# A fused image-text layer on Trainium2: patch rows of three images per embedding group, one row order, a feed-forward block that lags further

## The edit

Only the first two pairs are still embedded pair by pair. The other twelve images are embedded in four groups of three images (111 rows), two groups in iteration 0 and two in iteration 1; their normalised rows go to a tile `tokn` and are then copied by DMA to partitions 0 to 36 of each image. Iterations 2 and later hold no embedding. Every image has the same row order, so one causal mask and one store per image suffice. The bias of the embedding is added on PE by a seventh matmul with the identity, in place of an addition on DVE. The FFN lags more: both images of pair i - 1 are done in iteration i, and the last projection of image (i - 2, 1) too; what is left over runs behind the last iteration. ACT instead of DVE copies the transposed FFN input `fxT` out of PSUM. All engines' programs are reordered accordingly; iteration 0 and iteration 1 are now unrolled. The core of the diff:

```diff
+GROUP = 3
+TRIPLE = GROUP * IMG
+WHOLE = 2
+TILES = WHOLE + 2 * (PAIRS - WHOLE) // GROUP
...
-        pat = sb("pat", [P, PK, ROWS])
-        emb = sb("emb", [P, E])
+        pat = sb("pat", [P, WHOLE, PK, ROWS])
+        pat3 = sb("pat3", [P, TILES - WHOLE, PK, TRIPLE])
+        tokn = sb("tokn", [P, TILES, E])
...
+        EMB_PS = (M1[:, 0:E], U_ps[:, 0:E], U_ps[:, 0:E], G_ps[:, 0:E], M1[:, 0:E], M1[:, 0:E])
+        WSUM_PS = G_ps[:, 0:3]
...
+        LAST_BANKS = ((M0, M1), (G_ps, U_ps))
+
...
+            def load_patches(t):
+                if t < WHOLE:
+                    sp.dma_start(pat[:, t], patches[t]).then_inc(ld_pat[t], 16)
+                    return
+                for m, n in enumerate(tile_images(t)):
+                    at = n % 2 * B_AT
+                    sp.dma_start(pat3[:, t - WHOLE, :, m * IMG:(m + 1) * IMG], patches[n // 2][:, :, at:at + IMG])\
+                        .then_inc(ld_pat[t], 16)
+
...
+            def place_tokens(t):
+                sp.wait_ge(s_tok, t + 1 - WHOLE)
+                if t != WHOLE:
+                    sp.wait_ge(ld_tok, tokens_landed(t - 1))
+                for m, n in enumerate(tile_images(t)):
+                    sp.dma_start(h[0:IMG, n], tokn[m * IMG:(m + 1) * IMG, t]).then_inc(ld_tok, 16)
+
+            def store(n):
+                sp.wait_ge(s_res, n + 1)
+                sp.dma_start(out[n], res[0:T, n % 2]).then_inc(stored[n % 2], 16)
 
...
+            load_ffn(wg_f, w_gateT, EK)
+            load_ffn(wu_f, w_upT, EK)
+            load_ffn(wd_f, w_downT, IK)
+            load_patches(WHOLE)
+            load_patches(WHOLE + 1)
+            for m in range(GROUP):
+                sp.dma_start(rows3[m * IMG:(m + 1) * IMG], tok_rows[0:IMG, 0:2]).then_inc(ld_row3, 16)
+            sp.dma_start(rows[ROWS:TRIPLE, 2:4], tok_rows[0:TRIPLE - ROWS, 2:4]).then_inc(ld_row3, 16)
+            sp.dma_start(h[IMG:T, 2:BATCH], txt[2:BATCH].rearrange("n t e -> t n e")).then_inc(ld_txt, 16)
+            for t in range(WHOLE + 2, TILES):
+                load_patches(t)
+            for t in range(WHOLE, TILES):
+                place_tokens(t)
+            for n in range(BATCH):
+                store(n)
+            sp.wait_ge(ld_tok, tokens_landed(TILES - 1))
+            for x in range(2):
+                sp.wait_ge(stored[x], PAIRS * 16)
 
...
+            def evac_fxT(i, x):
+                act.wait_ge(s_fxT_ps, i * 2 + x + 1)
+                act.copy(fxT[:, x].rearrange("p k t -> p (k t)"), ints(G_ps)[:, 0:EK * T]).then_inc(s_fxT, 1)
+
...
-            def embed_stats(i):
-                dve.wait_ge(s_emb_ps, i + 1)
-                dve.tensor_tensor(emb[0:ROWS], emb_ps[0:ROWS], tokbias[0:ROWS], ALU.add).then_inc(s_emb, 1)
-                dve.wait_ge(ld_row, N_ROW)
-                dve.wait_ge(s_emb, i + 1)
-                dve.bn_stats(e_st[0:ROWS], emb[0:ROWS]).then_inc(s_est, 1)
-                dve.wait_ge(ld_row, N_ROW)
-                dve.wait_ge(s_est, i + 1)
-                dve.bn_aggr(e_mv[0:ROWS], e_st[0:ROWS]).then_inc(s_emv, 1)
-                dve.wait_ge(s_emv, i + 1)
-                dve.scalar_tensor_tensor(embn[0:ROWS], emb[0:ROWS], e_mv[0:ROWS, 0:1], gam[0:ROWS],
+            def embed_stats(t):
+                r = tile_rows(t)
+                dve.wait_ge(s_emb_ps, t + 1)
+                dve.bn_stats(e_st[0:r], EMB_PS[t][0:r]).then_inc(s_est, 1)
+                dve.wait_ge(s_est, t + 1)
+                dve.bn_aggr(e_mv[0:r], e_st[0:r]).then_inc(s_emv, 1)
+                dve.wait_ge(s_emv, t + 1)
+                dve.scalar_tensor_tensor(embn[0:r], EMB_PS[t][0:r], e_mv[0:r, 0:1], gam[0:r],
                                          ALU.subtract, ALU.mult).then_inc(s_embn, 1)
 
-            def embed_norm(i):
-                dve.wait_ge(s_ers, i + 1)
-                dve.wait_ge(s_embn, i + 1)
-                for x, at in ((0, 0), (1, B_AT)):
-                    dve.scalar_tensor_tensor(hrow(i, x, at, at + IMG), embn[at:at + IMG], e_rs[at:at + IMG],
-                                             bet[at:at + IMG], ALU.mult, ALU.add).then_inc(s_h[x], 1)
-
...
+            def embed_norm(t):
+                dve.wait_ge(s_ers, t + 1)
+                dve.wait_ge(s_embn, t + 1)
+                if t < WHOLE:
+                    for x, at in ((0, 0), (1, B_AT)):
+                        embed_rows(h[0:IMG, t * 2 + x], at, at + IMG, s_h[x])
+                else:
+                    embed_rows(tokn[0:TRIPLE, t], 0, TRIPLE, s_tok)
+
...
-            def evac_fxT(i, x):
-                dve.wait_ge(s_fxT_ps, i * 2 + x + 1)
-                dve.tensor_copy(fxT[:, x].rearrange("p k t -> p (k t)"), ints(G_ps)[:, 0:EK * T]).then_inc(s_fxT, 1)
 
...
+            end = PAIRS - 1
+            attn_out(end, 1)
+            hidden_int(end - 1, 1)
+            ln2_stats(end, 1)
+            ln2_aggr(end, 1)
+            centre(end, 1)
+            input_max(end, 1)
+            gate(end, 0, 0, END_BANKS)
+            input_step(end, 1)
+            input_inverse(end, 1)
+            input_round(end, 1)
+            input_int(end, 1)
+            up(end, 0, 0, END_BANKS)
+            ffn_out(end - 1, 1)
+            gate(end, 0, 1, END_BANKS)
+            up(end, 0, 1, END_BANKS)
+            gate(end, 1, 0, LAST_BANKS)
+            hidden_max(end, 0)
+            up(end, 1, 0, LAST_BANKS)
+            gate(end, 1, 1, LAST_BANKS)
+            up(end, 1, 1, LAST_BANKS)
+            hidden_scale(end, 0)
+            hidden_max(end, 1)
+            hidden_scale(end, 1)
+            hidden_int(end, 0)
+            hidden_int(end, 1)
+            ffn_out(end, 0, S_ps[:, 1])
+            ffn_out(end, 1)
 
...
+            def embed(t):
+                r = tile_rows(t)
+                if t < WHOLE:
+                    pe.wait_ge(ld_pat[t], 16)
+                    bias = tokbias
+                else:
+                    pe.wait_ge(ld_pat[t], GROUP * 16)
+                    pe.wait_ge(set_dve, 2)
+                    bias = rows3[:, 0]
+                if t == 2 or t == 5:
+                    pe.wait_ge(s_embn, t)
+                if t == 3:
+                    pe.wait_ge(wscale, 1)
+                if t == 4:
+                    pe.wait_ge(s_y, 2)
+                tile = pat[:, t] if t < WHOLE else pat3[:, t - WHOLE]
+                for k in range(PK):
+                    pe.matmul(EMB_PS[t][0:r], tile[:, k], w_emb[:, k], start=k == 0, stop=False)
+                if t == 0:
+                    pe.wait_ge(ld_ident, N_IDENT)
+                    pe.wait_ge(set_dve, 1)
+                pe.matmul(EMB_PS[t][0:r], ident[0:r, 0:r], bias[0:r], start=False, stop=True).then_inc(s_emb_ps, 1)
+
...
             def iteration(i, last=False):
-                ffn = i is not 0
+                first, second = i is 0, i is 1
+                if first:
+                    pe.wait_ge(set_pool, 9)
+                    pe.wait_ge(ld_const, N_CONST)
                 scores(i, 0)
-                if ffn:
-                    transpose_y(i - 1, 1)
-                project_v(i)
-                if not last:
-                    embed(i + 1)
-                if not ffn:
-                    pe.wait_ge(wabs, 3)
-                    pe.matmul(U_ps[:, 0:3], ones[:], w_abs[:, 0:3], start=True, stop=True).then_inc(wsum, 1)
+                if first:
+                    embed(1)
+                if not (first or second):
+                    transpose_hid(i - 2, 1)
+                if not first:
+                    project_v(i)
+                if second:
+                    embed(4)
+                    pe.wait_ge(wternary, 1)
+                if not first:
+                    gate(i - 1, 0, 0)
+                if not (first or second):
+                    down(i - 2, 1)
                 scores_T(i, 0)
                 transpose_max(i, 0)
-                if ffn:
-                    transpose_hid(i - 1, 0)
-                add_max_mask(i, 0)
-                if ffn:
-                    down(i - 1, 0)
-                    transpose_fx(i - 1, 1)
-                    gate(i - 1, 1, 0)
+                if second:
+                    pe.wait_ge(wternary, 2)
+                if not first:
+                    up(i - 1, 0, 0)
+                    gate(i - 1, 0, 1)
+                add_max_mask(i, 0, 0)
+                if not first:
+                    up(i - 1, 0, 1)
+                add_max_mask(i, 0, 1)
+                if first:
+                    pe.wait_ge(s_nmT, 1)
+                    project_v(i)
+                    pe.wait_ge(wabs, 3)
+                    pe.matmul(WSUM_PS, ones[:], w_abs[:, 0:3], start=True, stop=True).then_inc(wsum, 1)
+                if second:
+                    embed(5)
                 values(i, 0)
-                if ffn:
-                    up(i - 1, 1, 0)
-                    gate(i - 1, 1, 1)
-                transpose_y(i, 0, last)
-                if ffn:
-                    up(i - 1, 1, 1)
 
                 scores(i, 1)
```

(73 more changed lines are left out.)

## The computation

```python
h = norm(concat(cls, patches(x) @ W + b) + pos) * gamma + beta   # 37 rows, E = 256
h = concat([h, txt], axis=1)                                       # 114 rows
h = h + attention(norm(h))     # 16 heads of 16, causal softmax, folded low-rank weights
z = norm(h)
def bitlinear(x, w): return act_quant(x) @ weight_quant(w).T
#   act_quant: round(x * 127 / max|x| of the row), scaled back
#   weight_quant: round(w / mean|w|) clipped to -1..1, scaled back
out = h + bitlinear(silu(bitlinear(z, w_gate)) * bitlinear(z, w_up), w_down)   # inner 1024
```

## The kernel as it stood

| quantity | value |
|---|---|
| profiled execution, time / span | 308.58 us / 306.7 us |
| PE (TensorE matmuls) busy | 234.9 us, 77% |
| DVE busy | 212.8 us, 69% |
| ACT busy | 130.7 us, 43% |
| POOL busy | 73.7 us, 24% |
| chain that ended last, by engine | PE 38%, DVE 21%, issue 15%, POOL 11%, ACT 9%, DMA 3% |
| 140 to 172 us (32 us): PE / DVE / ACT / POOL busy | 28.02 / 26.44 / 15.55 / 9.19 us |
| 290 to 307 us (17 us): PE / DVE / ACT busy, granted PE clock | 4.59 / 5.65 / 3.44 us, 0.60 |

### Its profile

The page is one execution under the profiler, slowest core; times in us unless marked ns, Lnnn a source line. Parts: engine busy times, 40 slices in busy tenths (PEclk is TensorE's granted clock), DMA queues, the critical chain, the costliest instruction groups (busy, mean ns, idle before and its releaser), DMA issues.

```text
span 306.7 us, 6388 instructions
## 1 busy us (share of the span) xinstructions
PE 234.9 (77%) x2294; PEld 164.9 (54%) x2294; DVE 212.8 (69%) x479; ACT 130.7 (43%) x179; POOL 73.7 (24%) x205
## 2 busy tenths in 40 slices
PE   2857877389879887988797879787978787774612
PEld 1635646156567556755675567556756655452402
DVE  0245567638977996799679967996798675767460
ACT  1124265405364536453645364436443644253220
POOL 1010122014231423142314231423142313031300
PEclk9989979959999999999999999999999997979565
DMA  7895100001000100010001000100000000000000
GB/s 215 295 379 116 40 0 3 0 0 43 17 2 16 40 15 0 15 40 15 0 15 40 15 0 15 40 15 0 15 0 15 0 17 0 17 0 15 17 0 15
DMA packets 7653, 11.58 MB, mean 38 GB/s; under 512 B 645, under 2 KB 5621, under 8 KB 7642
## 3 DMA queue, kind: packets, MB, share of 16 engines
q1 hardware_dynamic: 7182, 10.79, 12.0%
q10 hardware_dynamic: 460, 0.64, 0.7%
HBM read 9.56 MB, written 1.87 MB: 37 GB/s over the span
## 4 chain that ended last, share of the span: by engine, by line
PE 38%; DVE 21%; issue 15%; POOL 11%; ACT 9%; DMA 3%; DVEq 1%; POOLq 1%; SPq 0%; ACTq 0%
PE U_ps L962 5%; PE M L824 5%; PE G_ps L937 4%; POOL f_rs L371 4%; PE S_ps L859 3%; DVE ga L654 3%; PE S_ps L855 3%; DMA w_emb<-tok_w 3%; ACT th L482 3%; PE M L918 3%; DVE hid L660 3%; PE S_ps L884 3%; PE U_ps L949 2%; PE M L898 2%; POOL nmax_p L358 2%
## 5 line engine op out<-in xcount | busy, mean ns | idle before, releaser
L486 ACT ACTIVATE hq<-hid,hs 114x1024 f32<-114x1024 f32 x16 | 18.4, 1148 | 53.2 <-DVE hs L676 53.2
L364 POOL TENSOR_TENSOR h<-h,y 114x256 f32 (+1 forms) x16 | 11.6, 723 | 112.8 <-DVE y L615 112.8
L605 DVE TENSOR_REDUCE nmax<-S_ps 114x8 f32<-114x912 f32 x32 | 35.1, 1101 | 4.9 <-PE S_ps L859 4.8
L824 PE MATMUL M<-xnT,w_qkv 128*128 128x228 f32 x128 | 29.7, 377 | 6.2 <-ACT xnT L445 5.6
L654 DVE SCALAR_TENSOR_TENSOR ga<-th,G_ps 114x512 f32<-114x512 f32 x30 | 20.6, 688 | 17.8 <-ACT th L482 17.7
L482 ACT ACTIVATE th<-G_ps,xs 114x512 f32<-114x512 f32 x30 | 20.6, 687 | 21.8 <-PE G_ps L937 21.7
L824 PEld LDWEIGHTS M<-xnT,w_qkv 128*128 128x128 f32 x128 | 24.7, 198 | 9.7 <-issue 6.4
L472 ACT ACTIVATE prob<-S_ps 114x912 f32<-114x912 f32 x32 | 28.1, 936 | 1.4 <-PE S_ps L884 1.4
L937 PE MATMUL G_ps<-wg,fxT 128*114 128x512 bf16 x60 | 18.6, 391 | 11.3 <-DVE fxT L649 8.5
L868 PE MATMUL S_ps<-qT,kT 32*114 32x114 f32 x512 | 17.9, 278 | 10.2 <-DVE nmax L605 10.2
L660 DVE TENSOR_TENSOR hid<-ga,U_ps 114x512 f32<-114x512 f32 x30 | 20.6, 688 | 4.7 <-PE U_ps L949 2.9
(11 more groups left out here) (122 smaller groups left out, 435.7 us busy)
## 6 DMA issues: line engine op xcount, KB each, us to landing
pat<-patches SPq DMA_DIRECT2D x8, 303.0 KB, 2.9
wg_f<-w_gateT SPq DMA_DIRECT2D x1, 1024.0 KB, 4.9
wu_f<-w_upT SPq DMA_DIRECT2D x1, 1024.0 KB, 7.2
wd_f<-w_downT SPq DMA_DIRECT2D x1, 1024.0 KB, 9.6
out<-res SPq DMA_DIRECT2D x8, 114.0 KB
w_emb<-tok_w SPq DMA_DIRECT2D x1, 768.0 KB, 8.4
attn<-w_attn SPq DMA_DIRECT2D x1, 640.0 KB, 9.5
h<-txt SPq DMA_DIRECT2D x1, 539.0 KB
```

What stands on the lines that cost most here:

```text
L605: dve.tensor_reduce(nmax[0:T, p * 2 * HPB:(p + 1) * 2 * HPB].rearrange("p (j c) -> p j c", j=2), S_ps[0:T, p * 2:p * 2 + 2, 0:HPB * T].rea ...
L824: mm = pe.matmul(M1[:, f * 2 * T:(f + 1) * 2 * T], w_qkv[:, k, s * E + f * P:s * E + (f + 1) * P], xnT[:, k], start=k == 0, stop=k == EK - 1)
```

## Forecast, written ahead of the run

The loop was taken as bounded first by PE and by the waits of its fixed order. Sum: 308.4 - 15 - 4 + 3 - 1, about 291 us, 8 times in 10 between 281 and 302 us.

## Measured

Change in run time: +4.7%.

The changed kernel takes 323.99 us (median; 323.89 to 326.14), against 310.17 us of the kernel before (four executions of each; 307.87 to 311.98 before): a ratio of 1.0466, 95% interval 1.0365 to 1.0567. The forecast was 291 us. The profiled execution took 324.03 us, its span is 322.2 us.

What follows compares the result with a forecast made beforehand.

Steps and rivals of the forecast that it cites:

- the term for the stretch up to iteration 2: Start through iteration 1: less FFN, three more group embeddings, earlier weight loads and bias on PE; minus 4 us in all.
- The loop: Iterations 2 to 6: embedding leaves PE (2.75 us) and DVE, period 30.5 to about 27.5 us; minus 15 us.
- The drain: Behind the last iteration: greater lag leaves a gate, an up and a maximum of one more image; plus 3 us.
- the single store: At the end of the kernel: one store in place of three, about minus 1 us.
- The rival named in the forecast: Loop hangs on normalisation chain, stays 30.5 us; two extra 2.75 us embeddings, drain plus 5: 319 us; slower given 0.05.

## Afterwards

### Why the prediction was wrong

**Main cause of the outcome: two waits for DMA at the start.** The changed kernel loads the table of bias and gains, 404 KB, as one transfer of 101 rows; the kernel before cut it into 96 and 5 rows, on another queue. It reached DVE at 27.5 us in place of 6.2, 25.35 us after its issue (16 GB/s), and the transfers issued behind it were late too. With the cut put back and nothing else changed, it came at 10.7 us and the kernel took 308.75 us in place of 323.99, 1.0029 of the kernel before in the same series and so no longer measurably slower than before. Second, DVE's program waits for another small table, which only the grouped embedding uses, ahead of the first normalisation, for 20.1 us. With that wait moved behind the normalisation of pair 1 the kernel took 311.60 us. With both mended it took 295.37 us, 4.0% faster than before. Of the 34.6 us by which the attention of iteration 0 starts later, nothing is left then, though part comes back in iteration 0, which takes 45.0 us in place of 37.1.

**Why 101 rows are slow.** The runs show that the row count decides: 101 rows on the same queue in the same place are slow, 96 and 5 are fast, 48 and 53 lie between (21.6 us), and copies of 37 rows landed after 5.8 us where 32 and 5 rows took 1.8. The traces do not name the DMA engine of a packet, but they time each packet, and here a packet is one row. In the changed kernel the 4 KB rows of the table go one at a time, one every 155 ns from 7.47 to 13.7 us and more slowly behind that; cut into 96 and 5, they are all moved within 2.9 us, with a dozen and more under way at once. The rows of the 37-row copies go one at a time too, those of the 32 and 5 rows up to twelve at once. Of the 128 rows of the attention weights, issued next, 120 are moved by 13.8 us; the last eight, a sixteenth, begin at 26.7 us and go one at a time. By these figures the table went through one DMA engine of the 16, and the share that the attention weights had on that engine waited behind it. The Trainium skill ("DMA: Bandwidth & Descriptors", section "Why a DMA increments its semaphore by 16 and not by 1") states that a transfer uses the largest number of engines, at most 16, that divides the size of the slowest dimension of both its sides, and names 96 partitions as giving 16 and 127 as giving one. By that rule 101, 53 and 37 rows get one engine, 96, 48 and 32 get 16. The order of the measured landings agrees with it in all four cases, and so do the packets just told.

**The step that failed** is the term for the stretch up to iteration 2. The forecast put it at minus 4 us, "with the earlier weight loads and the bias on PE"; it measured +48.5 us (143.8 against 95.3). It reckoned the start by engine work (embeddings added, FFN parts taken out) and took it that transfers issued earlier land earlier. The loads were rewritten by the change, and the forecast had no term for the row count of a transfer or the place of a wait. 34.6 us of the miss lie ahead of iteration 0. Iteration 0 adds 2.9 us. Iteration 1 adds 11.0 us, in which DVE waits 8.3 us for the copies of normalised rows, a new transfer that the forecast did not price; with 32 and 5 rows in place of 37, on top of the two mended waits, the time fell from 295.4 to 288.8 us. Even then iteration 2 starts at 109.9 us, 14.6 later than before, so the minus 4 us would not have come with these three mends; what the rest is was not separated.

**The loop: right in direction, too small.** Forecast was 3 us less in each of five iterations, 15 us in all, from 2.75 us of embedding matmuls that leave PE and an idle time that shrinks a little. It measured 5.3 us each (30.5 to 25.2), 26.5 us in all: 14.3 us less PE work, as reckoned, and 12.2 us less idle time. PE is busy for 94% of the loop, 87% before, at a granted clock of 1.00 in both. How much of this is the new order of the FFN pieces, the lag, the single row order, or the move of a copy from DVE to ACT was not separated.

**The drain: wrong sign.** The longer lag was to cost 3 us behind the last iteration, and the single store to give back 1. The last iteration, drain and store together took 6.5 us less: 53.7 to 48.9 us up to the last result, and 4.9 to 3.2 us behind it. The last iteration itself carries no embedding in either kernel, so its gain is not embedding work that left; PE is busy for 33.9 us of it against 32.5, and what made the rest shorter was not separated.

**The rival named in the forecast**, a loop that hangs on the chain through the normalisations and keeps its 30.5 us, did not come about, though the time it gave (319 us) is near the measured one. The loop took 25.2 us, and the loss stands in the start, for which that rival had only 5.5 us of two more embeddings. The kernel with both start waits mended (295.4 us), and with the copies cut too (288.8 us), comes near the forecast of 291 us, but by errors that cancel and so by luck: with both waits mended the stretch up to iteration 2 is 20.4 us longer than before, where 4 less were forecast, the five iterations are 26.6 us shorter in place of 15, and the end is 6.3 us shorter in place of 2 us longer.

**What stays open.** With both waits mended, iteration 0 still takes 45.0 us and iteration 1 46.5 us, against 34.2 and 33.0 before; cutting the copies brought iteration 1 to 40.1 us. In iteration 0 DVE waits 7.8 us for the texts of pair 1, which come with those of pairs 2 to 7 as one transfer of 77 rows, 1,078 KB, about 13 us after its issue. In the run with both waits mended, 980 of its 1,078 packets are moved by 34.5 us; the last 98 begin at 36.5 us, just when the last packet of the second table has ended. That table is three transfers of 37 rows and one of 10, whose 121 packets take from 26.4 to 36.5 us. By the packets, then, the 37-row transfers ahead of the texts stand behind this wait too; no run cut them. Loading the grouped patches in long pieces in place of 148-byte ones gave 1.6 us with the slow table ahead of them; what the short pieces cost in the mended kernel was not tried.

### What to carry to other kernels

Read a rewritten set of loads as closely as a rewritten loop: note each transfer's row count, its place in the queue, and what it holds up. Where a kernel cuts a load in an odd place, here 96 rows and 5, ask what the cut buys before joining the parts: here 96 and 5 rows, or 32 and 5, went fast, and 101 or 37 went one row at a time. A wait for something that is needed late belongs late in the engine's program, for an engine that runs in order holds back all that is ready behind it, as DVE did here for 20.1 us.

### What was not expected of the hardware

One transfer of 101 rows, 404 KB, went one 4 KB row at a time, at best one every 155 ns, and slowed the others behind it on its queue: the issue of the next transfer took 7.75 us in place of 0.35, and 640 KB of attention weights landed 26.2 us after their issue in place of 8.9, because eight of their 128 rows were moved only after the table. A copy within SBUF of three times 37 rows of 1 KB landed 5.8 us after the last issue; six transfers of 32 and 5 rows with the same bytes took 1.8 us.
